# Mixture of experts on one core: low weights in a ring of four, fewer spills, and all late folds inside the first routing

### Which function is being tuned?

```python
# one mixture: E = 8 experts, K = 2 of them for each token, D = 256, hidden 512
abel_out = gelu(xn @ abel_w + abel_b)
topw, topi = top_k(xn @ moe_gate_w + moe_gate_b, 2)
w_dense = sum(one_hot(topi, E) * softmax(topw)[..., None], axis=-2)
h = gelu(einsum('bsd,edh->ebsh', xn, ew1) + eb1)
eo = einsum('ebsh,ehd->ebsd', h, ew2) + eb2
moe_out = einsum('ebsd,bse->bsd', eo, w_dense)
for i in range(3): moe_out = moe_out @ expm(gens[i])      # folded into ew2
gate = sigmoid(concat([abel_out, moe_out]) @ gc_w + gc_b)
y = x + abel_out * (1 - gate) + moe_out * gate
```

### Which lines change?

The low weights of an expert go to place `e % 4` of a ring of four. Only groups 0 to 3 are spilled out of `xs` (and in the second mixture out of `ab`) and returned. The dense results of groups 4 to 7 of the first mixture are still stored, because the attention reads them, but behind the routing. Weights of experts 0 and 1 are loaded within the routing, those of 2 and 3 when the first rows have come, and each later expert's when the expert four before it is done. All late folds use bank 1 and run two to a step from routing step 4 on. The semaphore for the bias is dropped and the one of the down products takes its count, so waits on it are offset by `out_past`.

```diff
+        LOWS = 4
-        low1_in = under("low1_in", [P, E, KC, H], F32)
+        low1_in = under("low1_in", [P, LOWS, KC, H], F32)
-        low2_in = under("low2_in", [P, E, HC, C], F32)
+        low2_in = under("low2_in", [P, LOWS, HC, C], F32)
-            ALONG = 3
-            fold_bank = lambda n: 7 if n >= ALONG and n % 2 else 1
+            ALONG = NG // 2
+            out_past = r * (SLOTS + 1) + 1
...
@@ vector
+                    if r == 0 and g > ALONG:
+                        rest_late(2 * (g - ALONG) - 1)
+                    if r == 0 and g >= ALONG:
+                        rest_late(2 * (g - ALONG))
                     if g > EARLY_GROUPS:
                         locate(v, g)
...
-                    if r == 0 and g >= NG - 2:
-                        rest_late(g - NG + 2)
...
                 for p in range(NG // 2, NG):
                     dense_gate(ORDER[p])
-                    if r == 0:
-                        rest_late(2 + p - NG // 2)
-                for n in range(2 + NG // 2, LATE_FOLDS):
-                    rest_late(n)
+                if r == 0:
+                    rest_late(LATE_FOLDS - 1)
...
@@ sync
                 def fetch_weights(e):
                     after(sp, low_ld, WEIGHTS * e)
+                    if e < LOWS:
+                        sp.wait_ge(spilled[e], BACK)
+                        sp.wait_ge(zab_ok, GT * (step_of[e] + 1))
+                    else:
+                        sp.wait_ge(dn_ps, sp.value_load(done[0:1, e - LOWS:e - LOWS + 1], min_val=out_past, max_val=out_past + SLOTS))
...
-                    spill(p)
-                    if 0 <= p - (3 if r == 0 else 5) < EARLY:
-                        fetch_weights(p - (3 if r == 0 else 5))
-                    if r == 0 and p >= NG - 2:
-                        store_fold(p - NG + 2)
+                    if ORDER[p] < LOWS:
+                        spill(p)
+                        if p >= 3:
+                            fetch_weights(p - 3 if r == 0 else (p - 3) // 2)
+                    elif r == 0:
+                        for n in (2 * (p - LOWS) - 1, 2 * (p - LOWS)):
+                            if n >= 0:
+                                store_fold(n)
+                        if p == LOWS + 1:
+                            fetch_weights(1)
...
-                for n in range(2, LATE_FOLDS):
-                    store_fold(n)
+                if r == 0:
+                    store_fold(LATE_FOLDS - 1)
                 sp.wait_ge(x_ld[RING - 1], 16)
-                for e in range(EARLY, E):
+                for e in range(EARLY, LOWS):
                     fetch_weights(e)
                 if r == 0:
+                    for p in range(LOWS, NG):
+                        spill_dense(p)
...
                 sp.wait_ge(tables_ok, DONE)
+                for e in range(LOWS, E):
+                    fetch_weights(e)
-                for g in range(NG):
+                for g in range(LOWS):
...
@@ scalar
                     if p < NG and g >= EARLY_GROUPS:
                         residual(act, g)
+                    if r == 0 and p > ALONG:
+                        folded_late(2 * (p - ALONG - 1))
+                        turned_late(2 * (p - ALONG) - 1)
...
+                    if r == 0 and p > ALONG:
+                        folded_late(2 * (p - ALONG) - 1)
+                    if r == 0 and ALONG <= p < NG:
+                        turned_late(2 * (p - ALONG))
...
@@ tensor
                     if r == 0 and p + 3 < NG:
                         attend(p + 3)
+                    if r == 0 and p > ALONG:
+                        fold_late(2 * (p - ALONG - 1))
+                        turn_late(2 * (p - ALONG) - 1)
...
-                    if r == 0 and NG - ALONG < p < NG:
-                        fold_late(p - NG + ALONG - 1)
-                        turn_late(p - NG + ALONG)
+                    if r == 0 and ALONG < p < NG:
+                        fold_late(2 * (p - ALONG) - 1)
+                        turn_late(2 * (p - ALONG))
...
                 if r == 0:
-                    fold_late(ALONG - 1)
-                    turn_late(ALONG)
+                    fold_late(LATE_FOLDS - 1)
...
-                for n in range(ALONG, LATE_FOLDS):
-                    if n + 1 < LATE_FOLDS:
-                        turn_late(n + 1)
-                    fold_late(n)
```

More of the change, by code:

```diff
@@ L928, in mixture @@
             LATE_FOLDS = 2 * E - FOLDS if r == 0 else 0
-            ALONG = 3
-            fold_bank = lambda n: 7 if n >= ALONG and n % 2 else 1
+            ALONG = NG // 2
+            assert r == 1 or LATE_FOLDS == 2 * ALONG
             cb = Arena(flat(xh))
@@ L956, in mixture @@
             low_ld = s("weights_loaded")
-            bias_ps, bias_ok = s("bias_ps"), s("bias")
+            bias_ok = s("bias")
             WEIGHTS = 48 if r == 1 else 32
             spilled = [s(f"spilled{k}") for k in range(4)]
-            BACK = 32 * NG // 4
+            BACK = 32
             RETURNED = ((xs, xs_out), (ab, ab_out)) if r == 1 else ((xs, xs_out),)
             if r == 1:
-                y_ld = [(spilled[k], BACK + 32 * NG // 4) for k in range(RING)]
+                y_ld = [(spilled[k], BACK + 32) for k in range(RING)]
                 z_ok, ez_ok, gate_ok, x2_ok, o_st = s("z"), s("ez"), s("gate"), s("x2"), s("stored")
@@ L992, in since @@
                 if not isinstance(value, int) or value >= 1:
-                    eng.wait_ge(semaphore, past + value)
+                    eng.wait_ge(semaphore, (out_past if semaphore is dn_ps else past) + value)
             def over_tiles(eng, step=None, run=None):
@@ L1101, in rest_late @@
                     after(v, late_st[n % 2], 16 * (n // 2))
-                    v.tensor_tensor(late_rest[n % 2], bank[:, fold_bank(n), :].rearrange("p (h c) -> p h c", h=HH), ew2[:, hs, e, :],
+                    v.tensor_tensor(late_rest[n % 2], bank[:, 1, :].rearrange("p (h c) -> p h c", h=HH), ew2[:, hs, e, :],
                                     ALU.subtract).then_inc(rest_ok, 1)
@@ L1158, in vector @@
                 v.tensor_copy(trow, row).then_inc(tables_ok, 1)
-                v.tensor_scalar(done, tincl, 1.0, float(past), ALU.max, ALU.add).then_inc(tables_ok, 1)
+                v.tensor_scalar(done, tincl, float(out_past), None, ALU.add).then_inc(tables_ok, 1)
                 v.wait_ge(ed_ok, 1)
@@ L1196, in results_part @@
                                      min_val=0, max_val=E - 1)
-                    v.wait_ge(dn_ps, past + j + 1)
+                    v.wait_ge(dn_ps, out_past + j + 1)
                     after(v, y_st[k], 16 * turn)
@@ L1323, in spill, with spill_dense @@
                     sp.dma_start(xs_out[g], xs[:, tiles(g), :].rearrange("p t c -> p (t c)")).then_inc(spilled[g % 4], 16)
+                    spill_dense(p)
+                def spill_dense(p):
+                    g = ORDER[p]
                     sp.wait_ge(gelu_ok, p + 1)
@@ L1328, in fetch_weights @@
                     after(sp, low_ld, WEIGHTS * e)
[L1330 to L1333, removed]
+                    if e < LOWS:
[3 more added lines that the diff above has]
+                        sp.wait_ge(dn_ps, sp.value_load(done[0:1, e - LOWS:e - LOWS + 1], min_val=out_past, max_val=out_past + SLOTS))
+                    sp.dma_start(low1_in[:, e % LOWS].rearrange("p c h -> p (c h)"), low1[e]).then_inc(low_ld, 16)
+                    sp.dma_start(low2_in[:, e % LOWS].rearrange("p h c -> p (h c)"), low2[e]).then_inc(low_ld, 16)
                     if r == 1:
@@ L1358, in sync @@
                     sp.dma_start(xg[bass.ds(at, P), :], zero[:]).then_inc(padded, 16)
-                for n in range(2, LATE_FOLDS):
-                    store_fold(n)
+                if r == 0:
+                    store_fold(LATE_FOLDS - 1)
                 sp.wait_ge(x_ld[RING - 1], 16)
-                for e in range(EARLY, E):
-                    if r == 0 and e == FOLDS // 2:
-                        for k in range(2):
-                            sp.wait_ge(late_st[k], 16 * LATE_FOLDS // 2)
+                for e in range(EARLY, LOWS):
                     fetch_weights(e)
                 if r == 0:
+                    for p in range(LOWS, NG):
+                        spill_dense(p)
                     sp.wait_ge(fold_ok, LATE_FOLDS)
@@ L1373, in sync @@
                 sp.wait_ge(tables_ok, DONE)
-                for g in range(NG):
-                    if g < E - 1:
-                        sp.wait_ge(dn_ps, sp.value_load(done[0:1, g:g + 1], min_val=past + 1, max_val=past + SLOTS))
-                    else:
-                        sp.wait_ge(dn_ps, past + SLOTS)
-                    sp.wait_ge(spilled[g % 4], BACK + 16 * len(RETURNED) * (g // 4))
+                if r == 0:
+                    for k in range(2):
+                        sp.wait_ge(late_st[k], 16 * LATE_FOLDS // 2)
+                for e in range(LOWS, E):
+                    fetch_weights(e)
```

(39 more changed lines are left out.)

### What did one profiled run look like?

The page is one execution under the profiler, slowest core; times in us unless marked ns, Lnnn a source line. Parts: engine busy times, 40 slices in busy tenths (PEclk is TensorE's granted clock), DMA queues, the critical chain, the costliest instruction groups (busy, mean ns, idle before and its releaser), DMA issues.

```text
span 1407.2 us, 26058 instructions
## 1 busy us (share of the span) xinstructions
PE 1181.9 (84%) x7280; PEld 1023.8 (73%) x7281; DVE 861.3 (61%) x2756; ACT 495.7 (35%) x967; POOL 412.1 (29%) x480
## 2 busy tenths in 40 slices
PE   6796876965699999992699998999882799999958
PEld 5664655854488989992588987888772689998947
DVE  6435765753556666664776658767545466666646
ACT  1111551332343444441233333343342334444435
POOL 3001111565334444441000000104454244444420
PEclk9897995876899999996899999999896799999979
DMA  9400221345583333325011011001257663343347
GB/s 303 135 0 7 83 103 70 132 164 200 172 268 113 90 90 91 89 85 207 0 46 46 1 46 46 1 1 56 79 220 239 209 222 105 105 136 106 104 173 254
DMA packets 75727, 161.73 MB, mean 115 GB/s; under 512 B 11302, under 2 KB 36594, under 8 KB 75642
## 3 DMA queue, kind: packets, MB, share of 16 engines
q1 hardware_dynamic: 55082, 105.45, 21.7%
q0 software_dynamic: 19776, 54.45, 12.7%
q10 hardware_dynamic: 784, 0.79, 0.2%
HBM read 88.92 MB, written 71.73 MB: 114 GB/s over the span
## 4 chain that ended last, share of the span: by engine, by line
PE 62%; DVE 6%; issue 5%; DMA 3%; another core or an unknown queue 2%; ACT 2%; SPq 1%; POOL 1%; POOLq 0%; DVEq 0%; ACTq 0%
PE bank L2095 16%; PE bank L1639 9%; PE bank L1640 8%; PE bank L1641 8%; PE bank L1498 5%; PE bank L1665 4%; PE bank L1718 2%; PE bank L1648 2%; PE bank L2153 2%; DMA xh<-slots_in 1%; PE bank L1541 1%; PE bank L186 1%; PE bank L2106 1%; PE bank L1492 1%
## 5 line engine op out<-in xcount | busy, mean ns | idle before, releaser
L1639 PE MATMUL bank<-ew,rows 128*128 x852 | 298.1, 350 | 4.5 <-DVE rows L1178 2.4
L1640 PE MATMUL bank<-low_in,rows 128*128 x852 | 272.7, 320 | 0.0
L1641 PE MATMUL bank<-ew,rows 128*128 x852 | 272.0, 319 | 0.0
L1315 POOL DMA_INDIRECT results<-xh x142 | 142.0, 1000 | 291.5 <-DVE xh L1206 273.1
L1639 PEld LDWEIGHTS bank<-ew,rows 128*128 128x128 f32 x852 | 161.5, 190 | 15.2 <-issue 8.4
L1641 PEld LDWEIGHTS bank<-ew,rows 128*128 128x128 f32 x852 | 161.1, 189 | 12.1
L1640 PEld LDWEIGHTS bank<-low_in,rows 128*128 128x128 f32 x852 | 162.2, 190 | 5.9
L1465 ACT ACTIVATE xh<-bank 128x512 f32<-128x512 f32 x142 | 85.1, 599 | 217.7 <-PE bank L1641 217.7
L1215 DVE TENSOR_TENSOR rows<-bank,rows 128x512 fp32r<-128x512 f32 x142 | 98.2, 691 | 96.1 <-ACT rows L198 80.7
L1294 POOL DMA_INDIRECT slots_in<-xh,work x120 | 117.3, 978 | 102.0 <-DVE work L1074 68.7
L634 POOL TENSOR_TENSOR work<-work,mhalf 128x8 f32<-128x8 f32 (+1 forms) x22 | 38.7, 1761 | 333.6 <-DVE work L627 333.5
(11 more groups left out here) (334 smaller groups left out, 2043.6 us busy)
## 6 DMA issues: line engine op xcount, KB each, us to landing
xh<-slots_in POOLq DMA_DIRECT2D x142, 129.0 KB
low_in<-low SPq DMA_DIRECT2D x32, 512.0 KB
xh<-results SPq DMA_DIRECT2D x14, 1032.0 KB, 5.3
residual<-xs SPq DMA_DIRECT2D x16, 512.0 KB
dense<-ab SPq DMA_DIRECT2D x16, 512.0 KB
xs<-residual SPq DMA_DIRECT2D x16, 512.0 KB
ab<-dense SPq DMA_DIRECT2D x9, 512.0 KB, 9.5
xs<-in_L_attn_a_x_dram SPq DMA_DIRECT2D x4, 1024.0 KB
```

What stands on the lines that cost most here:

```text
L1315: pool.indirect_dma_start(out=yg, out_offset=bass.IndirectOffsetOnAxis(ap=back[j % RING], axis=0), in_=yr[j % RING], in_offset=None).then_ ...
L1639: pe.matmul(o, hi, f32r(high(c)), start=(c == 0), stop=False)
L1640: pe.matmul(o, hi, f32r(low(c)), start=False, stop=False)
L1641: last = pe.matmul(o, lo, f32r(high(c)), start=False, stop=(stop and c == chunks[-1]))
```

### How long did it take before?

| | |
|---|---|
| time before, median of 3 runs | 1404.46 us (1401.08 to 1406.32) |
| the profiled execution's own time | 1408.87 us |
| its span | 1407.2 us |
| mean granted TensorE clock | 0.914 |
| PE busy | 1181.9 us (84%) |
| VectorE busy | 861.3 us (61%) |
| ScalarE busy | 495.7 us (35%) |
| GpSimd busy | 412.1 us (29%) |
| read from and written to memory | 88.92 MB and 71.73 MB |
| first mixture's tile loop begins | 382.4 us |
| second mixture's tile loop begins | about 1099 us |

### What did the forecast say?

It saw the change acting where little overlaps: between each routing's end and the first expert tiles, and tiles just behind. 8 + 5 + 6 + 2 = 21 us took 1404.5 to about 1383 us, 8 times in 10 between 1366 and 1398 us.

### What happened to the run time?

New time over old: 1.0022, so close to no change.

| | before | after |
|---|---|---|
| median time, 42 runs each | 1404.4 us | 1406.64 us |
| spread of these runs | 1399.51 to 1408.92 us | 1402.04 to 1415.95 us |
| ratio to before, 95% interval | | 1.0022 [1.0013, 1.0032] |
| the profiled execution's own time, its span | 1408.87 us, 1407.2 us | 1414.57 us, 1412.9 us |
| moved to and from memory | 161.73 MB | 149.15 MB |

The change makes the kernel 2 us slower (1404.4 to 1406.64 us).

What follows compares the result with a forecast made beforehand.

Steps and rivals of the forecast that it cites:

- the first term: End of the first routing: without folds there, the first tile could start near 374 us, 8 us less.
- the other 13 us of the forecast: Second mixture's earlier zero stores, 5 us, and first tiles, 6 us in the second mixture and 2 us in the first.
- First mixture, 8 us for the folds taken off the end: Behind the last scatter: first up matmul at 382.37 us could start near 374 us without late folds, 8 us less.
- First mixture, steps: Routing steps: spills of four groups lost against two folds each and their serial chain, taken to cancel, 0 us.
- The other side: First routing: the folds' serial chain stretches four steps by 8 us each, scatters end 32 us later, about 1415 us; slower 0.05.
- Second mixture, 5 us by earlier zero stores: Before the second mixture's tiles: fewer spills let SyncE reach the zero stores some 5 us earlier, as far as scatters allow.
- First tiles, 6 us in the second mixture and 2 us in the first: First tiles: two experts' weights fetched instead of six, so less stalling under heavy transfers; 6 us and 2 us back.
- The 10 us read from the window of 1095 to 1150 us: Second mixture's first tiles: 308 matmuls took 55 us, 45 us at the later pace, so 10 us of stalls.
- The ring never makes TensorE wait: Expert weights: asked for some three experts ahead, so the ring should never make TensorE wait.

Runs made afterwards that it cites:

- folds alone: The kernel before with only the late folds moved, two to a routing step in bank 1, all spills and eight low-weight places kept: 1.0021 of the kernel before.
- ring alone: The changed kernel with all late folds put back where they stood before; ring of four experts and fewer spills stay: 1.0001 of the kernel before.
- dense stores spread: The changed kernel with the dense-result stores of groups 4 to 7 moved to one behind each of the weights of experts 4 to 7: 1.0011 of the kernel before.
- folds alone with the odd difference first: The kernel before with late folds two to a step and the odd fold's difference taken ahead of choosing, no ring, all spills: 0.9971 of the kernel before.

### Why was the prediction wrong?

The forecast was 1383 us, 21 us less; measured was 1406.64 us, 2 us more. The main cause of the measured outcome: the folds left the end of the first routing, which was worth 7.8 us there, but inside the steps they made TensorE wait for VectorE, and the last rows were scattered 10.0 us later. Moving one difference of VectorE ahead of the choosing, with nothing else changed, turned 1.0022 into 0.9939 of the time before.

This is not the whole miss of 23 us. That line moved, the kernel is 8.6 us faster, about the 8 us of the first term; the other 13 us of the forecast, for the second mixture and for the first tiles, did not come: with the ring and the fewer spills alone, from which they were to come, the kernel took 1.0001 [0.9979, 1.0023] of the time before.

- **First mixture, 8 us for the folds taken off the end.** Right as a mechanism and in size: from the first fetch of rows to the first up product the profile shows 12.1 us before and 4.3 us after.
- **First mixture, steps: two folds more against four groups of spills less, "I take these to cancel: 0 us".** This is the step that failed. From the location of group 3 to that of group 7, four steps, it took 53.1 us before and 66.4 us after, 13.3 us more; 3.5 us of that was made up by an earlier start. The spills gave nothing back: with the ring and fewer spills alone, traffic in the steps fell from 224 to 118 GB/s and they took 53.3 us. The folds alone made them 64.9 us. The prediction named the serial chain and the difference ahead of the locating, but gave it no price. That there is one could be read off the diff: VectorE takes the odd difference behind the choosing, TensorE has the next fold in front of the dense branch and the logits, and both orders together put the choosing and TensorE's work one after the other, 17.0 us from group 5 to 6 where it was 13.1 us before. With the difference ahead of the choosing this step is 13.4 us, and the four take 54.9 us. The chain is not all: 7.7 of the 13.3 us came from group 3 to 4, where the moved difference has no part (14.8 us with it); and before, the step from group 4 to 5 held 11.9 us of waiting whose cause is open, so that the count before was no clean base either.
- **The other side, named with 1415 us for 8 us a step.** The right mechanism, at 3.3 us a step in the mean (7.7, -1.0, 3.9 and 2.7 us) and not 8 us; a slower kernel was given a chance of 0.05, with the case of no change at 0.09, far too little for a term that had been set to zero without a row.
- **Second mixture, 5 us by earlier zero stores.** Did not come. SyncE's fetch of expert 1's weights stood 5.2 us ahead of the first zero store, but the ends of the regions, for which these stores wait too, were written by VectorE at 1073.6 us before, when SyncE was done with the last spill at 1075.9 us, so some 2 us could be had; after, they were written at 1078.8 us and SyncE was free at 1079.8 us. With the ring and fewer spills alone the first zero store did come earlier, 7.8 us behind the last location instead of 9.9 us, but the eight of them then took 14.8 us instead of 13.0 us, and the first fetch of rows followed that location after 25.7 us instead of 26.5 us. The next limit stood right behind the one removed.
- **First tiles, 6 us in the second mixture and 2 us in the first.** Mis-sourced. From the first fetch of rows to the first load of results the second mixture took 265.7 us before; it took 268.0 us after, 265.4 us with the ring alone, 266.7 us with the difference moved and 266.9 us with the dense stores spread. The two kernels with the folds moved but no ring took 266.8 and 265.3 us, so the ring gave nothing here. The 10 us read from the window of 1095 to 1150 us were mostly its first 15 us: no up product until 1099.4 us, then a clock of 0.76. From 1110 to 1150 us TensorE issued 260 matmuls where the later pace gives 274, about 2 us. In the first mixture the way from the first up product to the attention became longer, 262.4 us against 259.1 us, instead of 2 us shorter. With the ring alone it was 262.0 us and with the folds alone 260.6 us, so both parts of the change seem to have a share. One piece of it is seen: TensorE waits 3.35 us for rows at 402 us after and 2.63 us with the ring alone, while a burst of stores runs; before, its waits for rows there come to 2.2 us. The rest is not explained.
- **The ring never makes TensorE wait.** Borne out as far as seen: weights of later experts are asked for about 30 us apart, and the second mixture's later window does 1162 matmuls in 170 us, against 1163.

### What carries over to other kernels?

Work moved from a bare stretch into a busy pipeline is priced by the order of every engine that touches it. Follow one round of the pipeline through all engines' programs and ask at each wait what else stands in front of the producer and behind the consumer; here one 0.69 us operation in the wrong place cost 11.7 us (1.0022 against 0.9939), more than the 7.8 us that the move gained. Where a term is "these two cancel", each side needs its own row. And a window that begins before the first tile does not measure stalls: start it when the engine runs at full clock.

### What did the runs show of the hardware?

TensorE begins slowly behind a long wait. In the kernel after it stood idle for 16.74 us before the first tile, and the first up product took 0.79 us; before, it came straight from the folds, and the same product took 0.49 us. The windows from 380 to 390 us, before and then after, show the granted clock at full speed (2.4 GHz) and at 0.66, a mix of full and half speed:

```profile
380.00:390.00 10.00, 7.26 (x43) 5.86 (x43) 3.84 (x10) 5.20 (x9) 0.55 (x1) 1.00 0.53 172
```

```profile
380.00:390.00 10.00, 8.54 (x38) 6.50 (x39) 2.54 (x8) 4.45 (x8) 1.36 (x3) 0.66 0.49 161
```

The Trainium skill, "TensorE: Matmul & The Clock Gate", Part 1, says that the throttled state is the default and that activity releases it; this trace agrees. The same shows in the steps: a fold's product took 3.75 us behind the 3.56 us wait and 1.97 us where the wait was 0.89 us, so a wait in front of TensorE can cost more than its own length. It need not: with the folds alone a wait of 3.55 us in front of the same product was followed by 1.97 us, at a granted clock of 1.00. What the slow start cost in all was not measured by itself.

Cutting 12.6 MB of transfers, and halving the rate in the steps, changed neither the time (1.0001 [0.9979, 1.0023]) nor the steps (46.4 us from group 4 to 7 in both) by an amount that these runs resolve.

Between 285 and 294 us six of the seven traces have matmuls of 0.17 us with gaps of 0.5 to 2.4 us that the profile puts down to issue. The kernel before:

```profile
289.00 0.17 PE L1498 MATMUL bank<-abw,work 128*128 128x8 f32 x1 [1.24 <-issue]
291.11 0.17 PE L1498 MATMUL bank<-abw,work 128*128 128x8 f32 x1 [1.94 <-issue]
291.81 0.17 PE L1498 MATMUL bank<-abw,work 128*128 128x8 f32 x1 [0.53 <-issue]
```

The seventh trace, folds alone with the odd difference first, has none of these gaps, and there group 3 was located at 290.4 us, 4 to 7 us earlier than in the others, although its code and its transfers up to that point are those of the folds-alone kernel. So an execution may lose or win some 5 us here; what the matmuls wait for is not known from these runs. The second mixture has such a place too: its code is the same after, with the difference moved and with the dense stores spread, and yet its step from group 5 to 6 took 18.7, 13.6 and 13.6 us in their traces. A difference of a few us between two single traces is therefore no proof by itself.
